# Expert weights brought to their tile by SBUF-to-SBUF transfers instead of VectorE copies

### Which function is being tuned?

```python
logits = (xt @ Wr + br) / TEMP
probs = softmax(logits)
w, idx = top_k(probs, 2)
w = w / sum(w)
comb = zeros((T, E)).at[arange(T)[:, None], idx].add(w)
h = gelu(einsum('td,edh->teh', xt, W1) + b1, approximate=False)
o = einsum('teh,eho->teo', h, W2) + b2
y = xt + einsum('teo,te->to', o, comb)
```

### What was edited?

SyncE issues one transfer per tile from `expert` to `own[r]`, behind the transfers of the step's rows; for the first two steps all four weight transfers come ahead of the first rows. Each adds 16 to the semaphore of the rows (`rows_in`), whose totals double. VectorE's copies, its reading of the expert numbers, the semaphore `w_s` and the waits on it go. A weight transfer waits, as the rows do, until the scatter of the step eight before has landed (`yout`); the copy had waited until TensorE was done with that step (`y_p`).

```diff
-    rows_in = [sig(f"rows_in{i}", 32) for i in range(R3)]
+    rows_in = [sig(f"rows_in{i}", 64) for i in range(R3)]
...
     def expert_sp(sp):
 
         sp.wait_ge(table.sem, 1)
+        sp.wait_ge(w["loaded3"].sem, w["loaded3"].at(0))
+        held = {}
+
+        def weights(i, r):
+            es = experts_of(sp, held, i, r)
+            for h in range(tiles_of(i)):
+                sp.dma_start(own[r][:, h, :], w["expert"][:, bass.ds(es[h], 1), :].rearrange("p o c -> p (o c)")).then_inc(rows_in[r].sem, 16)
 
         def step(i, k, r):
             if i is None:
                 return
+            if isinstance(i, int) and i == 0:
+                for j in range(PARTED):
+                    weights(j, j)
             word = sp.value_load(tablei[0:1, 1, bass.ds(2 * i, 1)], min_val=0, max_val=(1 << 2 * PLACE_BITS) - 1)
...
                 sp.dma_start(rows[r][:, h, :], disp[bass.ds(at, P), :]).then_inc(rows_first.sem if isinstance(i, int) and i + h == 0 else rows_in[r].sem, 16)
+            if not parted(i):
+                weights(i, r)
...
     def expert_dve(dve):
...
-        held = {}
 
         def step(i, k, r):
-            if i is not None:
-
-                es = experts_of(dve, held, i, r)
-                if y_p.due(i - R3):
-                    dve.wait_ge(y_p.sem, y_p.at(i - R3))
-                for h in range(tiles_of(i)):
-                    done = dve.tensor_copy(own[r][:, h, :], w["expert"][:, bass.ds(es[h], 1), :].rearrange("p o c -> p (o c)"))
-                done.then_inc(w_s.sem, 2)
...
-                pe.wait_ge(rows_in[r].sem, rows_in[r].at(k, 16 * (tiles_of(i) if r else 1)))
+                pe.wait_ge(rows_in[r].sem, rows_in[r].at(k, 32 * tiles_of(i) if r else 48))
```

More of the change, by code:

```diff
@@ L1591, in experts @@
     table = t["table"]
-    rows_in = [sig(f"rows_in{i}", 32) for i in range(R3)]
-    x_p, x_s, w_s, hid_p, hid_s, y_p, y_s = (sig(name, 2) for name in ("x_p", "x_s", "w_s", "hid_p", "hid_s", "y_p", "y_s"))
+    rows_in = [sig(f"rows_in{i}", 64) for i in range(R3)]
+    x_p, x_s, hid_p, hid_s, y_p, y_s = (sig(name, 2) for name in ("x_p", "x_s", "hid_p", "hid_s", "y_p", "y_s"))
     rows_first = sig("rows_first", 16)
     yout = [sig(f"yout{i}", 32) for i in range(R3)]
-    last_rows = [16 * sum(tiles_of(k * R3 + r) for k in range(NP // R3)) - (16 if r == 0 else 0) for r in range(R3)]
+    last_rows = [32 * sum(tiles_of(k * R3 + r) for k in range(NP // R3)) - (16 if r == 0 else 0) for r in range(R3)]
     sum_s, out_done = sig("sum_s", 2), sig("out_done")
@@ L1652, in step @@
                 return
+            if isinstance(i, int) and i == 0:
+                for j in range(PARTED):
+                    weights(j, j)
             word = sp.value_load(tablei[0:1, 1, bass.ds(2 * i, 1)], min_val=0, max_val=(1 << 2 * PLACE_BITS) - 1)
             if isinstance(i, int) and i == 0:
-                sp.wait_ge(w["loaded3"].sem, w["loaded3"].at(0))
                 for c in range(N_BLANK - BLANKS, N_BLANK):
@@ L1740, in gelued @@
             act.wait_ge(hid_p.sem, hid_p.at(j, h + 1))
-            if h == 0:
-                act.wait_ge(w_s.sem, w_s.at(j))
             for c in range(2):
@@ L1816, in turn_first @@
             elif h == 0 or i == 0:
-                pe.wait_ge(rows_in[i].sem, rows_in[i].at(0, 32 if i else 16))
+                pe.wait_ge(rows_in[i].sem, rows_in[i].at(0, 64 if i else 48))
             if i:
@@ L1824, in hidden_first @@
             pe.wait_ge(x_s.sem, x_s.at(j, h + 1))
-            if h == 0:
-                pe.wait_ge(w_s.sem, w_s.at(j))
             if j:
```

### Where does the old version spend its time?

How to read it: one execution, slowest core, us unless ns; L and a number is a source line. 1 busy time by engine, 2 the same in 40 slices (tenths; PEclk the granted TensorE clock), 3 DMA queues, 4 the chain that set the end, 5 groups by cost and what they waited for, 6 DMA issues and landing times. The chain is left out here.

```text
span 633.6 us, 14145 instructions
## 1 busy us (share of the span) xinstructions
PE 509.1 (80%) x4150; PEld 346.1 (55%) x4150; DVE 411.8 (65%) x1069; ACT 341.4 (54%) x733; POOL 359.6 (57%) x604
## 2 busy tenths in 40 slices
PE   5768799999999999988878888887659877777830
PEld 4523455555555555434745556555458776777720
DVE  6767778888888888842358888997556543333206
ACT  2027677777777777676236677765305443444310
POOL 3545877777777775343221677766634766555640
PEclk9759999999999999999889999998569979879975
DMA  3766454443333333100099999995113322222119
GB/s 101 165 169 180 113 128 105 105 105 103 102 102 101 106 102 89 22 4 2 9 360 381 373 368 368 369 363 112 38 40 87 83 75 77 73 77 71 54 41 360
DMA packets 78752, 90.01 MB, mean 142 GB/s; under 512 B 8396, under 2 KB 56033, under 8 KB 78689
## 3 DMA queue, kind: packets, MB, share of 16 engines
q1 hardware_dynamic: 72824, 79.67, 42.2%
q0 software_dynamic: 4576, 8.47, 4.1%
q10 hardware_dynamic: 1288, 1.11, 0.6%
HBM read 30.47 MB, written 59.72 MB: 142 GB/s over the span
## 5 line engine op out<-in xcount | busy, mean ns | idle before, releaser
L456 DVE TENSOR_REDUCE negmax<-p_dve 128x4 f32<-128x1024 f32 x128 | 156.3, 1223 | 47.4 <-PE p_dve L682 45.8
L574 ACT ACTIVATE probs<-p_exp 128x1024 f32<-128x1024 f32 x128 | 130.7, 1021 | 29.1 <-PE p_exp L656 28.3
L1641 POOL DMA_INDIRECT back<-XN2T,rows x79 | 82.4, 1043 | 63.7 <-DVE XN2T L1707 30.2
L1114 POOL DMA_INDIRECT disp<-pay,pos x64 | 66.5, 1039 | 30.5 <-issue 23.5
L673 PE MATMUL p_out<-probs,V 128*32 128x256 f32 x1024 | 75.2, 388 | 0.0
L1762 ACT ACTIVATE hid<-p_qkv,own 128x128 f32<-128x128 f32 x150 | 42.9, 374 | 31.9 <-remote 15.2
L682 PE MATMUL p_dve<-KS,QS 61*128 61x256 bf16 x512 | 51.7, 282 | 9.3 <-DVE negmax L456 9.2
L656 PE MATMUL p_exp<-QS,KS 64*128 64x256 bf16 x512 | 50.7, 277 | 10.6 <-ACT probs L574 5.9
L1802 PE MATMUL p_qkv<-XN2T,own 128*128 128x128 f32 x316 | 48.6, 302 | 8.9 <-ACT XN2T L1752 4.8
L1802 PEld LDWEIGHTS p_qkv<-XN2T,own 128*128 128x128 f32 x316 | 43.9, 214 | 11.6 <-issue 6.4
L1693 DVE COPY own<-expert 128x578 f32 x79 | 34.1, 473 | 7.6 <-issue 6.9
(11 more groups left out here) (272 smaller groups left out, 1206.0 us busy)
## 6 DMA issues: line engine op xcount, KB each, us to landing
disp<-fill SPq DMA_DIRECT2D x8, 4160.0 KB
scratch<-part SPq DMA_DIRECT2D x32, 192.0 KB, 2.1
KS<-scratch SPq DMA_DIRECT2D x32, 192.0 KB, 3.2
QS<-scratch SPq DMA_DIRECT2D x32, 192.0 KB, 4.2
rows<-disp SPq DMA_DIRECT2D x79, 65.0 KB, 2.2
scratch<-part SPq DMA_DIRECT2D x32, 128.0 KB, 1.9
own<-back SPq DMA_DIRECT2D x8, 512.0 KB
expert<-in_W_dram SPq DMA_DIRECT2D x1, 2064.0 KB, 8.7
```

The lines of the kernel that those rows point to most:

```text
L456: dve.tensor_reduce(negmax[q][:, i, :, 2 * hp:2 * hp + 2], p_dve[buf][:, :].rearrange("p (v w k) -> p v w k", v=HALF, k=S), AX.X, ALU.max, ...
L574: act.activation(probs[s % 4][:, :, :, :].rearrange("p v w q -> p (v w q)"), p_exp[:, :], ACT.Exp)\
L1114: pool.indirect_dma_start(out=disp, out_offset=bass.IndirectOffsetOnAxis(ap=pos[q][:, i, k:k + 1], axis=0), in_=pay[q][:, k, i, :], in_off ...
L1641: pool.indirect_dma_start(out=back, out_offset=bass.IndirectOffsetOnAxis(ap=rows[r][:, h, D + 1:ROW].bitcast(U32), axis=0), in_=y[r][:, h, :],
```

### How fast was the old version?

| what | before |
|---|---|
| median of 3 runs | 633.33 us (632.94 to 637.19) |
| the profiled execution: time, span | 635.48 us, 633.6 us |
| busy: TensorE, VectorE, ScalarE, GpSimd | 80%, 65%, 54%, 57% |
| stage: first transfer of rows issued, last one issued | 472.03 us, 590.4 us |
| last scatter by GpSimd begun | 612.4 us by the tile's list, 609.85 us in the chain |
| last 13 us (620 to 633), results read back and added: DMA share, rate | 1.00, 365 GB/s |
| 500 to 510 us: DMA share, rate | 0.34, 93 GB/s |

### Faster or slower?

The kernel now needs 6.2% more time.

The changed kernel takes 677.02 us (median of 10 runs, 669.23 to 683.34) against 633.64 us (10 runs) for the kernel before beside it: ratio 1.0617, 95% interval 1.0565 to 1.0668. Four of the ten runs after count as slow (over 1.5% above the fastest), and the ratio leaves them out. The medians are about 43 us apart, where 8 us had been forecast. The profiled execution took 678.26 us, with a span of 676.3 us.

What follows compares the result with a forecast made beforehand. SyncE's issuing was to become the expert stage's pace: 38 steps at 3.3 us, last rows 14 us later, 8 to 12 us of it kept; net of VectorE's 2 to 4 us gain about 8 us, so 641 us, range 628 to 657.

Steps and rivals of the forecast that it cites:

- Which engine becomes the pace: Expert stage: SyncE loses its lead and becomes the pace; 23.4 MB of weights find room in queues a third busy.
- What SyncE needs in a step: SyncE, expert stage: four transfers at 0.8 to 0.9 us each, 3.2 to 3.6 us a step against 3.0.
- The sum of the steps: Expert stage: 38 steps at 3.3 us are 125 us; last rows go out near 604 us instead of 590.
- What comes back at the end: End of the expert stage: consumers follow at once, so 8 to 12 of the 14 us delay count.
- The start: Before the first rows: four weight transfers (1.18 MB, 3.2 us at 365 GB/s) make the start some 3 us later.
- VectorE's relief: VectorE, expert stage: losing 79 copies (34.1 us) shortens its stream, a gain of 2 to 4 us.
- strongest way to the other side: Expert stage: SyncE stays ahead at about 2.5 us a step, GpSimd's waits shrink some 10 us; 623 us.

Runs made afterwards that it cites:

- the run with half of the transfers: The change, but SyncE brings only each step's first-tile weights (40 full-size transfers) and VectorE copies the second's (39); 655.23 us, ratio 1.0277 to the kernel before.

### Why was the prediction right in direction and wrong in size?

**The main cause.** SyncE's own work of issuing became the pace of the expert stage. With 79 further transfers it needed 4.23 us a step of two tiles where the stage had run at 3.03, without once being recorded as waiting for the scatter, and TensorE stood 35.8 + 19.0 us at the turning of the rows, 51.8 of them until a weight transfer had landed. That it is the issuing and not the bytes was shown by a kernel that kept VectorE's copies and added the same 79 transfers cut down to 2 of 578 numbers: it took 683.4 us against 639.4 for the kernel before on that chip (ratio 1.072), at 4.22 us a step, with the transfer engines busy for a share of 0.26. What goes with the size is some 0.28 us of an undisturbed step, 3.93 us against 3.65 with the narrow transfers.

**Which engine becomes the pace: right.** The prediction named SyncE's issues as what is added to the path, expected it to lose its lead, and left the 23.4 MB out of the sum as having room. The trace and the narrow transfers bear out the first two, and the third in the main.

**What SyncE needs in a step: wrong, and this is the failed step.** The prediction put each transfer on SyncE, a row's or a weight's, at 0.8 to 0.9 us with its register work, and so got 3.2 to 3.6 us for a step of four, 3.3 in the sum. Measured were 4.23 us, and 3.93 in undisturbed steps. With 39 steps, the 0.93 us between 3.3 and 4.23 are 36 us, about as much as the forecast missed (677 against 641). The 3.3 allowed 1.65 us for a step's two rows and as much for its two weights. In undisturbed steps the rows took 2.12, which is 0.47 more, and the weights 1.81 in the mean, 0.16 more; the last 0.30 is what disturbed steps add, in which an instruction takes longer or a gap stands before it without a recorded wait.

A part of this lay in the reading. The price came from two stretches of the kernel before, nine row transfers in 8.03 us and four in 3.16. Each runs from the start of its first issue to the end of its last, so nine transfers hold eight spacings: less one issue of 0.34 us, they are 0.96 us apart, and the four 0.94. That alone makes 3.8 us of a step of four. In the change, the read of a step's places, which follows the weights, took 534 ns in the median where it had taken 272. The issue of a weight transfer takes 486 ns in the median, that of a row transfer 336 (ns min/median/max, first and last start us):

```profile
L1675 SPq DMA_DIRECT2D rows<-disp x79: 3/336/712, 477.0 to 642.0; - x79
```

A weight transfer also brings register work: an expert word that is read every other step and taken apart, and its address. With fixed expert numbers, all bytes kept, the ratio fell from 1.062 to 1.030, so this work is about half of the loss, a third to two thirds by the intervals.

SyncE's slack before was also smaller than the prediction's prices make it, 3.03 less 1.6 to 1.8 us a step. The view of waits records 6.8 us of waiting for the scatter. The trace's single instructions show more: eight stops of 1.2 to 2.5 us, 14.3 together, at SyncE's wait, each over within 0.4 us of the landing of the scatter eight steps back. That is 0.4 us a step; most of the other 2.7 SyncE spent on its own work, which the second to fourth step, undisturbed, did in 1.85. SyncE's instructions took longer at times than in its clean stretches, before and after; what stretches them is open.

The Trainium skill ("DMA: Bandwidth & Descriptors", section "Why a DMA increments its semaphore by 16 and not by 1") gives 512 sequencer cycles for a copy instruction on what it calls the "previous generations", data transfer not included; with the 1.2 GHz that "Trainium Architecture — The Big Picture" (section "The five engines, in one table") states for SyncE that is an estimate of 427 ns. The traces lie to both sides of it, 336 and 486 ns, and with 486 ns at 8 and at 2312 bytes a partition they agree that the data has no part in it.

**The sum of the steps: 4 us off.** 38 steps at 3.3 us behind a start at 475 us end at 600 us and not at the 604 that went on into the forecast; that takes 39 steps, as many as passed.

**What comes back at the end: roughly right.** Of 14 us of delay at the last rows, 8 to 12 were to be left. Measured was a delay of 51.7 us, of which 9 came back because the last scatter began 12.9 us after the last rows and not 22.0.

**The start: near in size, for another reason.** Four weight transfers ahead of the first rows were to cost some 3 us, as their bytes take 3.2 us at 365 GB/s. The first rows went out at 476.96 us instead of 472.03, and TensorE's first turn began at 478.88 instead of 476.3, with the table finished 0.65 us later in this execution. From the first weight issue to the first rows 4.59 us passed, and with the narrow transfers, which bring 8 bytes a partition, 4.04: this too was mostly SyncE's own work, and that the bytes gave nearly the same number was luck.

**VectorE's relief: 2 to 4 us, not contradicted.** With the copies left out after the first eight steps and nothing added, the kernel took 0.9968 (0.9928 to 1.0008) of the time before, about 2 us that are not clear of zero; more than 5 us is ruled out. The forecast's strongest way to the other side, 623 us, needed both a SyncE that stays ahead at about 2.5 us a step and some 10 us from the relief; neither held.

### What carries over to other kernels?

SyncE shows no busy time in this profile, yet it runs a serial program of table reads, register operations and issues. Before more transfers are given to such an engine, put its whole time per step, issues and gaps together, against the step of the stage, and not the best stretch of it; and where a stretch must do, divide it by the spacings in it and not by the transfers. Whether an added transfer costs by its bytes or by its issue is settled by one run that sends the same transfers narrow: here 8 bytes a partition cost as much as 2312, ratio 1.072 against 1.062. Taking most of VectorE's 34 us of copies away gained no more than 5 us and perhaps nothing, while bringing the weights by SyncE, which had some 0.4 us of slack a step, lengthened the step by 1.2 us in the mean.

### What did the runs show of the hardware?

The issue of a transfer on SyncE took 486 ns in the median from SBUF to SBUF at either width, also with a fixed address (488 ns), and about 336 ns for the rows from DRAM; why the two differ was not tried.

The bytes do show in one place. The read of the places from `tablei` follows the weight issues directly. In the kernel before (where row issues precede it), in the change, and with narrow transfers, it took (ns min/median/max, first and last start us):

```profile
L1653 SPq TENSOR_LOAD <-tablei x40: 4/272/698, 470.7 to 589.5; - x40
```
```profile
L1663 SPq TENSOR_LOAD <-tablei x40: 270/534/622, 475.7 to 640.4; - x40
```
```profile
L1664 SPq TENSOR_LOAD <-tablei x40: 3/273/356, 480.2 to 644.7; - x40
```

Behind two full-size weight transfers the read takes 534 ns in the median, behind two narrow ones 273, so 0.26 us of a step goes with the size; behind a single full-size one, in the run with half of the transfers, it took 272. The difference did not show in the pace of the stage (4.23 against 4.22 us), as disturbed steps added 0.30 us to the 3.93 of the change and 0.57 to the 3.65 of the narrow transfers, whose kernel had VectorE's copies besides. The Trainium skill ("DMA: Bandwidth & Descriptors", section "Latency and other measured facts") puts the floor of a `tensor_load`, as this read is, at about 600 ns. The medians here are all lower, and the measurement decides.
